# Scaling the second half of w_q earlier, reordering the lead-in and shortening the FFN scale chain in a language-model layer

## The diff under test

- The second half of `w_q` has its norm taken in the same round as the values', in the first block; its high half is made in the lead of the main block, where the square sum stood, and not after slot 0. The two DMAs that load values and second half are issued ahead of the residual's.
- ScalarE multiplies the pad row (four tiles), VectorE only adds the separator row, after the first weight scales. The keys' rest goes from VectorE to GpSimd. ScalarE normalises both groups before it copies the transposed ones.
- The value jobs of the last lead slot stand between the maxima of head 1, step by step, and ten lead jobs (before: eight) use four banks.
- `fc_marks` are made from slot 5 on (before: 6); `pr_diag` in slot 6 (before: 13); the split of `u` in slots 13 and 14 (before: all in 13). `scales()` works on four columns at a time.

```diff
-            ROUNDS = (slice(KVD, VALUES), slice(VALUES, Q_LAST), slice(Q_LAST, WO))
+            ROUNDS = (slice(KVD, VALUES), slice(VALUES, WO))
...
+                    sp.dma_start(wv_f, w_kvu[:, VALUE_COLS].rearrange("p (k c) -> p k c", c=C)).then_inc(w_in[VALUES], 16)
+                    sp.dma_start(wq_f[:, :, NH * HD // 2:NH * HD], q_cols[:, 1]).then_inc(w_in[Q_LAST], 16)
                     sp.wait_ge(rows_patched, KT // 2)
...
                     pool.wait_ge(xn_ready2, NG)
+                    weight_rest(pool, KEYS)
                     weight_rest(pool, Q_FIRST)
...
-                    for m in range(KT // 2):
-                        ins = dve.tensor_scalar(patch[:, m, :], pad_sep[:, 0, :], is_pad[:, m:m + 1], None, ALU.mult)
-                    then(ins)
...
+                    for m in range(KT // 2):
+                        act.activation(patch[:, m, :], pad_sep[:, 0, :], ACT.Copy,
+                                       scale=odd_kind[:, 1, m:m + 1]).then_inc(pads_placed, 1)
...
-                            if m == 0:
-                                weight_low(dve, KEYS)
...
                     normalise(0)
-                    x_high(0)
                     root(1)
                     normalise(1)
+                    x_high(0)
                     x_high(1)
                     fast_weights()
-                    square_sum(act, squares, VALUES)
+                    for m in (VALUES, Q_LAST):
+                        square_sum(act, squares, m)
...
-            LEAD_JOBS = 8
+            LEAD_JOBS = 10
...
-            FC_MARKED_AT = range(6, 6 + KH)
+            FC_MARKED_AT = range(5, 5 + KH)
-            U_SPLIT_AT = 13
+            U_SPLIT_AT = (13, 14)
+            PR_DIAG_AT = 6
...
-                    square_sum(act, junk, Q_LAST)
+                    weight_high(act, Q_LAST)
                     job_high(("q", 0, 0))
-                    norm_roots(act, 2, S_BANK + 1)
...
-                        if s == 0:
-                            act.wait_ge(winv_ready, 3)
-                            weight_high(act, Q_LAST)
...
                     def scales():
 
-                        then(dve.tensor_single_scalar(pow2[:, WO:WO + 1].bitcast(I32), tops[:, 0:1].bitcast(I32),
-                                                      EXP_BITS, ALU.bitwise_and))
-                        then(dve.tensor_scalar(pow2[:, WO:WO + 1], pow2[:, WO:WO + 1], 2.0 ** -30, None, ALU.max))
-                        then(dve.reciprocal(winv[:, WO:WO + 1], pow2[:, WO:WO + 1]))
...
+                        then(dve.scalar_tensor_tensor(tops[:, 2:3], tops[:, 2:3], tops[:, 3:4], tops[:, 1:2],
                                                       ALU.mult, ALU.add))
+                        dve.wait_ge(factors_set, 2 * NT)
+                        then(dve.tensor_tensor(tops[:, :], tops[:, :], top_factors[:, :], ALU.mult))
+                        then(dve.tensor_tensor(small[:, :].bitcast(I32), tops[:, :].bitcast(I32),
+                                               exp_bits[:, 0:1].broadcast_to([P, NT]), ALU.bitwise_and))
+                        then(dve.tensor_tensor(small[:, :], small[:, :], least_tops[:, :], ALU.max))
+                        then(dve.reciprocal(inverse[:, :], small[:, :]))
...
-                    for st in range(NM):
-                        max_step(1, st)
-                    for job in jobs_of(-1):
-                        job_whole(job)
+                    for st in range(STEPS):
+                        job_part(jobs_of(-1)[st // 2], st % 2)
+                        if st < NM:
+                            max_step(1, st)
```

More of the change, by code:

```diff
@@ L186, in layer_kernel @@
             pad_sep_in = sem("pad_sep_in")
+            kinds_ready = sem("kinds_ready")
+            pads_placed = sem("pads_placed")
             rows_patched = sem("rows_patched")
@@ L282, in weight_rest @@
                 w, high, rest = MATRICES[n]
-                nth = n - Q_FIRST + 1
+                nth = n - KEYS + 1
                 pool.wait_ge(w_hi, n + 1)
@@ L313, in _ @@
                                          emb[BLK * half + BLK // 2:BLK * (half + 1), :, odd, :]).then_inc(resid_in, 16)
-                    sp.dma_start(wv_f, w_kvu[:, VALUE_COLS].rearrange("p (k c) -> p k c", c=C)).then_inc(w_in[VALUES], 16)
-                    sp.dma_start(wq_f[:, :, NH * HD // 2:NH * HD], q_cols[:, 1]).then_inc(w_in[Q_LAST], 16)
                     sp.wait_ge(resid_in, 64)
@@ L402, in _, with separators @@
                     dve.tensor_scalar(is_pad, back_odd, 0.0, None, ALU.is_equal)
-                    then(dve.tensor_scalar(is_sep, back_odd, -1.0, None, ALU.is_equal))
-                    dve.wait_ge(pad_sep_in, 16)
+                    dve.tensor_scalar(is_sep, back_odd, -1.0, None, ALU.is_equal).then_inc(kinds_ready, 1)
                     dve.wait_ge(consts_set, MEMSETS)
-                    for m in range(KT // 2):
-                        ins = dve.tensor_scalar(patch[:, m, :], pad_sep[:, 0, :], is_pad[:, m:m + 1], None, ALU.mult)
-                    then(ins)
[L409 to L412, removed]
+                    def separators():
+                        dve.wait_ge(pads_placed, KT // 2)
+                        for m in range(KT // 2):
+                            ins = dve.scalar_tensor_tensor(patch[:, m, :], pad_sep[:, 1, :], is_sep[:, m:m + 1],
+                                                           patch[:, m, :], ALU.mult, ALU.add)
+                        then(ins)
                     def statistics(g):
@@ L465, in _ @@
                     weight_scales(dve, then, 0)
+                    separators()
                     weight_low(dve, KVD)
@@ L493, in _ @@
                     norm_roots(act, 0, NORM_BANK)
+                    act.wait_ge(kinds_ready, 1)
+                    act.wait_ge(pad_sep_in, 16)
+                    for m in range(KT // 2):
+                        act.activation(patch[:, m, :], pad_sep[:, 0, :], ACT.Copy,
+                                       scale=odd_kind[:, 1, m:m + 1]).then_inc(pads_placed, 1)
                     def fast_weights():
@@ L644, in layer_kernel @@
             tops = sb(main, "tops", [P, NT], F32)
-            small = sb(main, "small", [P, 4], F32)
+            small = sb(main, "small", [P, NT], F32)
+            inverse = sb(main, "inverse", [P, NT], F32)
+            top_factors = sb(main, "top_factors", [P, NT], F32)
+            least_tops = sb(main, "least_tops", [P, NT], F32)
             S_BANK, M_BANK, O_BANK, J_BANK = 0, 2, 4, 6
@@ L678, in layer_kernel @@
             gaps_set = sem("gaps_set")
+            factors_set = sem("factors_set")
             scales_ready = sem("scales_ready")
@@ L753, in job_before @@
             def job_before(n):
-                return n - 4 if n < LEAD_JOBS else n - 2
+                return n - 4 if n < LEAD_JOBS + 2 else n - 2
             def values_done(h):
@@ L827, in _ @@
                         if s == 1:
-                            sp.wait_ge(w_rest, 2)
+                            sp.wait_ge(w_rest, 3)
                             sp.dma_start(wfc_f[:, :, :], w_fc.rearrange("(k p) n -> p k n", p=P)).then_inc(wfc_in, 16)
@@ L847, in _ @@
                     for n in range(2):
-                        pool.wait_ge(w_rest, 2)
+                        pool.wait_ge(w_rest, 3)
                         pool.wait_ge(one_row_set, 1 + n)
@@ L865, in then @@
                         pool.wait_ge(pool_step, steps[0])
-                    pool.memset(u_parts[:, :, :, :], 0.0).then_inc(gaps_set, 1)
                     def row_scales(rows, width_, nth):
@@ L890, in _ @@
                                                ALU.subtract).then_inc(lo_done, 1)
+                        if h == 1:
+                            for n, (factor, least) in enumerate(((1.0 / W_TOP, 2.0 ** -30 / W_TOP), (0.0, 1.0),
+                                                                 (1.0 * C, 2.0 ** -30), (1.0 / W_TOP, 2.0 ** -30 / W_TOP))):
+                                pool.memset(top_factors[:, n:n + 1], factor).then_inc(factors_set, 1)
+                                pool.memset(least_tops[:, n:n + 1], least).then_inc(factors_set, 1)
+                        if h == 0:
+                            pool.memset(u_parts[:, :, :, :], 0.0).then_inc(gaps_set, 1)
                         if h == PR_SUMMED_AT:
@@ L902, in _ @@
                             mark(fc_marks[:, m, :], wfc_f[:, m, :], KC + m, fc_marked)
-                        if h == U_SPLIT_AT:
-                            pool.wait_ge(gaps_set, 3)
+                        if h == PR_DIAG_AT:
                             for k in range(KC):
@@ L907, in _ @@
                                                    ALU.mult).then_inc(diag_set, 1)
+                        if h == U_SPLIT_AT[0]:
+                            pool.wait_ge(gaps_set, 3)
                             pool.wait_ge(scales_ready, 1)
@@ L914, in _ @@
```

(39 more changed lines are left out.)

## What the kernel has to compute

```python
h = take(table, positions(x))                      # x: [4, 1024] tokens, table 1026 x 256
n = layernorm(h)
kv = (n @ w_kv_down) @ w_kv_up                     # 256 -> 128 -> 2 * 1024
q, k, v = (n @ w_q), kv[..., :1024], kv[..., 1024:]   # 16 heads of 64
att = softmax(where(causal, q @ k.T * 64 ** -0.5, -inf))
h = h + (att @ v) @ w_out
n = layernorm(h)
s_fc = clip(mean(abs(w_fc), 1), 1e-5);  s_pr = clip(mean(abs(w_proj), 1), 1e-5)
a = n @ (clip(round(w_fc / s_fc), -1, 1) * s_fc).T + gate * (n @ v_.T @ fast_b.T @ u.T)
r = maximum(a, 0)
out = h + (r * r) @ (clip(round(w_proj / s_pr), -1, 1) * s_pr).T
```

## Where the time went without the edit

| | before |
|---|---|
| median of 3 runs | 240.16 us (238.19 to 244.26) |
| profiled execution, its own time | 238.27 us |
| span of the profiled core | 236.4 us |
| spans of the 8 cores | 231.1 to 236.4 us |
| busy: TensorE, weight loads | 176.7 us (75%), 124.6 us (53%) |
| busy: VectorE, ScalarE, GpSimd | 156.6, 127.3, 132.3 us |

### Profiler output for the unedited kernel

One profiled execution on the slowest core, in us unless ns is written; L12 is line 12 of the kernel. 1 busy time (PEld: TensorE's weight loads), 2 busy tenths in 40 slices (PEclk: granted clock), 3 DMA queues, 4 the chain that ended last, 5 costly groups with the idle time before them and its releaser, 6 DMA issues. The chain is left out here.

```text
span 236.4 us, 5353 instructions; the slowest of 8 cores (231.1 to 236.4 us)
## 1 busy us (share of the span) xinstructions
PE 176.7 (75%) x2017; PEld 124.6 (53%) x2017; DVE 156.6 (66%) x415; ACT 127.3 (54%) x235; POOL 132.3 (56%) x175
## 2 busy tenths in 40 slices
PE   0302468979429799899998989998665988968781
PEld 0302322235216567668686676786554877836561
DVE  5589644687604887888988797788734324585555
ACT  2442547416604566577676775687388533245560
POOL 8820419900393657868878676788389910033450
PEclk9999999558956999999999999999799799999999
DMA  4691642554602598422344233431000000000002
GB/s 92 187 125 23 134 132 56 123 121 105 222 0 46 129 235 219 102 64 67 75 103 100 60 67 81 102 69 34 3 0 4 0 3 4 0 0 0 3 0 89
DMA packets 14541, 17.62 MB, mean 75 GB/s; under 512 B 3618, under 2 KB 10034, under 8 KB 14516
## 3 DMA queue, kind: packets, MB, share of 16 engines
q1 hardware_dynamic: 13604, 16.22, 28.1%
q0 software_dynamic: 320, 1.05, 2.9%
q10 hardware_dynamic: 592, 0.02, 0.2%
HBM read 6.78 MB, written 0.52 MB: 31 GB/s over the span
## 5 line engine op out<-in xcount | busy, mean ns | idle before, releaser
L888 POOL TENSOR_TENSOR prob_lo<-prob 128x448 f16<-128x448 f32 (+1 forms) x80 | 76.4, 966 | 29.5 <-ACT prob L975 29.1
L975 ACT ACTIVATE prob<-ps,coef 128x448 f32<-128x448 f32 (+1 forms) x80 | 59.0, 739 | 46.4 <-PE ps L1221 46.2
L1264 PE MATMUL ps<-v_hi,prob 128*128 128x65 f16 x320 | 40.4, 198 | 9.9 <-POOL prob_lo L888 9.9
L1265 PE MATMUL ps<-v_lo,prob 128*128 128x64 f16 x320 | 40.4, 197 | 0.0
L1264 PEld LDWEIGHTS ps<-v_hi,prob 128*128 128x128 bf16 x320 | 31.4, 100 | 14.6 <-issue 8.2
L1216 PE MATMUL ps<-q,k 128*128 128x512 f16 (+7 forms) x128 | 34.3, 296 | 0.7 <-DMA q<-max_row 0.7
L1267 PE MATMUL ps<-v_hi,prob_lo 128*128 128x65 f16 x256 | 34.2, 197 | 0.0
L1265 PEld LDWEIGHTS ps<-v_lo,prob 128*128 128x128 bf16 x320 | 30.0, 101 | 7.5 <-issue 0.8
L1075 DVE TENSOR_REDUCE part_max<-ps 128x1 f32<-128x512 f32 x32 | 22.0, 687 | 15.1 <-PE ps L1238 14.9
L1221 PE MATMUL ps<-q,k 65*128 65x448 f16 (+6 forms) x112 | 30.0, 281 | 0.0
L1238 PE MATMUL ps<-k,q 128*128 128x512 f16 (+1 forms) x84 | 27.5, 355 | 2.2 <-DVE row_max_all L1080 2.2
(11 more groups left out here) (231 smaller groups left out, 419.2 us busy)
## 6 DMA issues: line engine op xcount, KB each, us to landing
k<-k_pair SPq DMA_DIRECT2D x48, 128.0 KB, 2.4
q<-q_pair SPq DMA_DIRECT2D x48, 64.0 KB, 2.0
wq_f<-L_attn_w_q SPq DMA_DIRECT2D x2, 512.0 KB, 6.9
wpr_f<-L_ffn_w_proj SPq DMA_DIRECT2D x1, 1024.0 KB, 6.2
wfc_f<-L_ffn_w_fc SPq DMA_DIRECT2D x1, 1024.0 KB, 8.7
wo_f<-L_attn_w_out SPq DMA_DIRECT2D x1, 1024.0 KB, 6.8
wk_f<-L_attn_w_kv_up SPq DMA_DIRECT2D x1, 512.0 KB, 6.5
resid<-emb SPq DMA_DIRECT2D x4, 128.0 KB, 2.7
```

Source lines behind the costliest of these rows:

```text
L888: pool.tensor_tensor(prob_lo[:, h % 2, span], prob[:, h % 2, span], prob[:, h % 2, :].bitcast(BF16)[:, 2 * span.start + 1:2 * span.stop:2] ...
L975: act.activation(prob[:, h % 2, g_at[g]:g_at[g] + g_width[g]], ps[:, S_BANK + n % 2, 0:g_width[g]], ACT.Exp, bias=coef[:, BIAS:BIAS + 1], ...
L1264: pe.matmul(dst, p_hi, v_hi[:, par, kt, a, :], start=(kt == 0), stop=False)
L1265: pe.matmul(dst[:, 0:HD], p_hi, v_lo[:, par, kt, a, :], start=False, stop=False)
```

## Measured

Change in run time: -7.2%.

The changed kernel takes 222.46 us (median of 4 runs, 221.23 to 224.0), the kernel before 240.51 us (median of 4 runs, 238.19 to 244.26). The medians differ by 18.05 us; the ratio is 0.928, with a 95% interval of 0.918 to 0.938. The profiled execution took 221.23 us, with spans of 213.2 to 219.4 us on the eight cores. A program on all cores has a second, slower state, in which one die lags at a lower clock: the ratios leave such runs out and the medians hold them (244.26 us is one; without it the median before is 240.16), and the profiled execution of the kernel before was in it, with 235.3 us in the median of its cores 0 to 3 and 231.3 us in that of cores 4 to 7.

What follows compares the result with a forecast made beforehand. TensorE was taken to carry most of the kernel but to wait for others where the change acts; 5.5 + 2 + 1 + 2 + 3 + 1 = 14.5 us, less 2, gave 12.5 us, or 227.5 us, with 222 to 233 us for 8 times in 10.

Steps and rivals of the forecast that it cites:

- The term for that stall and the clock after it: Slot 1: nearly all of TensorE's 5.57 us wait goes (5.5 us counted), and the clock staying up adds 2 us.
- The first block: First block: it loses the 1.27 us split of the keys on VectorE, about 1 us of it on the latent's path.
- The values' products between the maxima: Before slot 0: value jobs between the maxima of head 1 fill TensorE's waits, for an estimated 2 us.
- The late part: Late in the kernel: 1.5 us from maxima behind the scales, 1.5 from marks of w_fc, about 1 from u's divided split.
- The 2 us taken back: Earlier slots: 2 us off the gain, as they meet the layout transfers and the loads of the FFN weights sooner.

## Looking back

### Why the prediction was right in direction and short in size

The forecast was 227.5 us, in a range of 222 to 233; the kernel took 222.46 us, near the fast end of that range, against 240.51 before. The direction and the main mechanism were right. The sum of the terms was 12.5 us and the gain 18.05 us.

- **The main cause: the place of one weight task in GpSimd's list.** GpSimd had the rest of the second half of w_q ahead of the low probabilities of head 0, and this rest waited for ScalarE, which made the high half only after slot 0. TensorE stood 5.57 us at the first product of probabilities and values. With only this half made late again, and all else of the change kept, the kernel took 231.3 us and not 222.46, and the 5.57 us were back: 8.8 of the 18.05 us.
- **The term for that stall and the clock after it** was 5.5 + 2 = 7.5 us. Slots 0 to 2 became 9.2 us shorter (25.69 to 16.50 in the median core). The wait was sized right: from TensorE's transpose of the row maxima in slot 0 to the first product of probabilities and values it is 11.33 us before and 6.12 now, 5.2 us less. So was the clock. With the half late and 24 unused products in the wait, the granted clock behind it was 1.00 and not 0.50 (full rate, 2.4 GHz, against half, 1.2 GHz), and the stretch from that product to slot 2 took 11.99 us on every core and not 14.26: 2.3 us. What was left out is GpSimd's backlog: once free of the rest of w_q it made seven pieces of low probabilities in one go, 6.58 us before the change, and TensorE had to wait for one of them a second time, 1.21 us in the kernel with the half late. In the changed kernel the same stretch takes 10.38 us on every core, so the backlog costs 1.6 us. The Trainium skill, in "TensorE: Matmul & The Clock Gate", section "Part 1: The HAM clock gate (the "warmup" mystery)", says that "the default state is throttled, and activity releases the throttle"; the run with the filled wait agrees, as work that nobody reads was enough to hold the clock at 1.00.
- **The first block** was put at 1 us, for the 1.27 us split of the keys on VectorE. It gave 2.0 us (24.07 to 22.10 from the norm roots to the main block). With the keys' rest back on VectorE alone it was 23.23 us, so 1.1 us are that. The remaining 0.8 us was not counted, and no run isolated it. The weight scales now begin 0.28 us after the norm roots and not 1.87 (both in the median core), but that is not where it lies: with the keys' rest back the first variance comes 7.75 us after the norm roots, and 7.91 us in the kernel before, since the 1.67 us of the separator's patch on VectorE only moved behind the scales. By ScalarE's last copy of the transposed activations the gap is 0.4 us (17.79 against 17.35), where ScalarE now normalises both groups first; the rest comes behind it, where ScalarE of the profiled core waited 1.44 us for the values' load ahead of the latent's copies before, and now does not.
- **The values' products between the maxima** were put at 2 us, and this step failed. With them back behind the maxima the kernel took 220.37 us, not more than with them between. They do fill TensorE's waits, and TensorE comes to slot 0 2.1 us earlier (15.69 and not 17.84 us after the main block's first product), but there it waits 2.5 us for the transfer of head 2's queries, whose issue stands in SyncE's list behind the row of maxima of head 0. The transpose of the row maxima in slot 0 even comes 0.5 us later than before the change (20.60 us after that first product against 20.12); with the products behind the maxima it is 20.18, with the half of w_q late 20.12, so either put back regains it. The step looked at what TensorE waits for and not at what releases its next stretch.
- **The late part** was put at 4 us: 1.5 for the maxima behind the scales, 1.5 for fc_marks, 1 for the split of u. With all of it put back (the old chain of scales, the marks of w_fc a slot later, the diagonal of w_proj and the whole split of u in slot 13) the kernel took 229.59 us, so it is worth 7.1 us, of which 5.9 us show in the median core's trace, behind the maxima transpose of slot 13. With only GpSimd's places put back it took 226.18 us; the waits for the marks and for the low probabilities were back, that for the maxima was not. The waits fell by 4.1 us on the profiled cores, as forecast. What was missed is the clock again: the stretch had 0.90 or 0.95 before, on every core, and has 1.00 now, and on the profiled cores the same 388 products are busy 22.3 us and not 25.5. The prediction counted this effect in slot 1 and not here.
- **The 2 us taken back** for transfers that the earlier slots meet were needed on some cores alone. Slots 2 to 13 take 81.45 us before and 81.46 us after in the median core. But the time is that of the slowest core, and there they went from 82.34 to 83.56 us: the step from slot 2 to slot 3 grew from 8.49 to 9.72 us, with 1.4 us of wait for the transfer of queries in it. Two more cores of the changed kernel have a longer step there; before it was one core in all.

So of the 5.5 us that are missing in the forecast, 2.7 are in the last slots (6.7 against 4), 1.7 in slots 0 to 2, 1.0 in the first block and 2 in the amount taken back, less 2.5 for the values' products, which were counted at 2 and lost 0.5: 4.9 us by the medians of the stretches. The last block's median differs by another 0.9 us, which goes with one drop of the clock that cores of either kernel have and no gain of the change. That the forecast came as near as it did is in part luck, since the 2.5 us too much cover a third of the 7.4 us too little. The order in which ScalarE normalises, the pad rows on ScalarE, the earlier loads and the four banks for ten jobs were not put back alone, and their shares stay open.

### What to carry to other kernels

Look in the timeline for the long task in an engine's in-order list that waits for another engine, with work behind it that the busiest engine needs; moving its source earlier gave 8.8 us here, more than its own 4.4 us (1.15 on ScalarE, 1.12 and 2.12 on GpSimd). Price a stall of TensorE with what follows it, the backlog of the engine that was late and the half clock, and do so at every such stall, not at the largest alone. Before you count a reordering that fills waits, find the transfer or semaphore that opens the next stretch: if it doesn't come earlier, the gain turns into a wait there.

### What the runs showed of the hardware that I had not expected

The clock can fall with no long wait beside it: in the last slots the longest single wait of TensorE before was 2.2 us and all of them 7.3 to 8.9 us of 31.3 to 34.6, and the mean granted clock was 0.90 or 0.95 on each of the eight cores; with 4.0 or 4.8 us of waits in 26.3 or 27.2 us it was 1.00 on each. The waits alone do not decide it, though: with the late part put back two cores kept 1.00 through 8.9 us of waits, and the others had 0.86 to 0.95. And the clock can be held through a wait: 24 products of 128x512 on data that lay ready kept it at 1.00 through 5.3 us in which it otherwise fell to 0.50, for a gain of 2.3 us behind it in a kernel whose stall itself stayed.
